# Normalising half of the attention probabilities on VectorE instead of GpSimd

## The chip, the core and the metric

One core of a Trainium2 chip runs the whole kernel. The metric is device time in microseconds, from the first to the last instruction and a little around them; the time before is 3039.15 us, the median of three runs (3035.19 to 3050.45).

## The reference

A transformer block over 128 sequences of 128 tokens with 256 features: self-attention, cross-attention to a context of the same shape, and a gated feed-forward layer, each behind a LayerNorm and with a residual. Queries, keys, values and the attention weights are rounded to 8 bits; there are 16 heads of 16 features. Cut to what matters here:

```python
sim = einsum('bhid,bhjd->bhij', _fq(q, dq, 128.0, 8), _fq(k, dk, 128.0, 8)) * SCALE
attn = softmax(sim, axis=-1)
out = einsum('bhij,bhjd->bhid', _fq(attn, dw, 0.0, 8), _fq(v, dv, 128.0, 8))
```

`_fq(attn, dw, ...)` is round(attn / dw), clipped to 0 to 255, times dw. So a softmax row becomes exp(s - max) * (1 / sum) * (1 / dw), written as a byte.

## The kernel before

**Groups, turns and steps.** Four sequences make a group; there are 32 groups. A loop takes one group a turn, in 16 steps, and works on several groups at once at different depths (self-attention of the current one, cross-attention of the one before, feed-forward of the one before that, output of an older one). Each engine has its own hand-written program of the same 16 steps (`body` in each engine's block); the engines meet only through semaphores, and each works strictly in its own order. `JOBS` lists the matrix jobs of each step: transposes of a normalised input (`ctxT`, `ln1T`, `ln2T`, `ln3T`), projections (`q1`, `k1`, `v1`, `q2`, `k2`, `v2`), output projections (`wo1`, `wo2`) and the feed-forward layer (`gate`, `up`, `down`). They share three PSUM banks in turn.

**Halves.** In each step one half of a sequence's attention, 8 of its 16 heads, enters the pipeline. Steps 0 to 7 are the eight halves of the four sequences in self-attention, 8 to 15 those of the cross-attention. An even step is the first half of a sequence, an odd one its second half, and everything a half needs has two buffers, `r = t % 2`. The text calls the half that belongs to step t "half t" or simply t0 to t15. A half passes through these stations:

1. TensorE, one or two steps ahead: scores into PSUM tile `S` (L533). It waits until the exponentials of the half two before have been read from there (`exp_done`).
2. VectorE, one step ahead: `row_max` (L747, 8 heads x 128 columns at once), then `max_shift` (L754).
3. ScalarE, in step t: `exps` (L597), eight instructions of 128x128, one for each head, into `ex`. They wait for the shift and until the half two before, in the same buffer, is normalised. `ACT_SUMS[t]` says for how many of the two quarters (4 heads each) ScalarE also makes the row sums, by an accumulator; the profile shows each as an own ACTIVATION_READ_ACCUMULATOR.
4. VectorE, in step t+1: `row_sum` (L771) for the heads that ScalarE did not sum, then late residual additions, then `sum_inverse` (L779), the reciprocal.
5. GpSimd, in step t+1: `normalise` (L952), eight instructions of 128x128, float in, byte out. The bytes go into the lower half of each 16-bit word of `pn` (so with a stride of two bytes); read as float16 the small integer is a tiny number, which L604 scales back.
6. SP, in step t+2: one transposing DMA from `pn` to `pt` (L375), in the order of the halves.
7. TensorE, at the end of step t+2: the products with v (L549), after the step's jobs.

**The order on VectorE.** In a step: `row_sum` of the half before; late jobs (residual additions of the step before); `sum_inverse` of the half before; `row_max` of the next half; some jobs (for the transposes: `hq_lo` or `hf_lo`, L804); `max_shift` of the next half; casts of q and k (L791 to L794); the other jobs; LayerNorm statistics (L875, L880) at the end of steps 0, 3 and 4.

**The order on GpSimd.** In a step: `normalise` of the half before; then, in steps 1, 4 and 5, `ln_rstd` (four small instructions, L963 to L968), and in steps 4, 12 and 15 an addition of a bias over 128x1024 (L971).

**Semaphore.** One semaphore `norm_done` counts normalised halves; SP waits for n+1, ScalarE and VectorE for n-1 (the half two before).

Of the kernel before, what the change touches and what calls it, by code (L numbers as in the profile page):

```python
# [27 lines left out]
I8, U8, U16, I32 = mybir.dt.int8, mybir.dt.uint8, mybir.dt.uint16, mybir.dt.int32  # L28
ALU = mybir.AluOpType
# [3 lines left out]
P = 128  # L33
# [9 lines left out]
SCALE = DH ** -0.5  # L43
STEPS = 16
LOOP = 10
ACT_SUMS = (2, 2, 2, 2, 1, 1, 1, 0, 1, 1, 1, 0, 1, 1, 1, 2)


JOBS = [
# [105 lines left out]
def build(nc, a, out):  # L155
    ctx = ExitStack()
    with ctx:
# [3 lines left out]
        def sem(name):  # L161
            return ctx.enter_context(nc.semaphore(name))
# [68 lines left out]
        emptied = [sem(f"emptied{b}") for b in range(NL)]  # L231
        scores_done = sem("scores_done"); pv_done = sem("pv_done")
        max_done = sem("max_done"); shift_done = sem("shift_done"); exp_done = sem("exp_done")
        total_done = sem("total_done"); inv_done = sem("inv_done"); norm_done = sem("norm_done")
        pt_in = [sem(f"pt_in{r}") for r in range(2)]; o_done = sem("o_done")
        hi_done = {k: sem(f"{k}_hi") for k in ("ctxT", "ln1T", "ln2T", "ln3T")}
        bn_done = [sem(f"bn_done{s}") for s in (1, 2, 3)]
# [22 lines left out]
        def wait(eng, s, value):  # L260

            if not isinstance(value, int) or value > 0:
                eng.wait_ge(s, value)
# [72 lines left out]
        def _(sp):  # L336
# [31 lines left out]
            def turn(it, t):  # L368
                n, r = it.duo(t), t % 2

                sp.wait_ge(norm_done, n + 1)
                sp.sem_inc(sp_waited, 1)
                wait(sp, pv_done, n - 1)
                sp.sem_inc(sp_waited, 1)
                sp.dma_start_transpose(pt[:, r, :, :], pn[:, r, :].bitcast(F16)).then_inc(pt_in[r], 16)  # L375
# [206 lines left out]
        def _(act):  # L582
# [5 lines left out]
            def exps(it, t, q):  # L588

                n, r, att = it.duo(t), t % 2, t // 8  # L590
                if q == 0:
                    act.wait_ge(shift_done, n + 1)

                    wait(act, norm_done, n - 1)
                for h in range(4 * q, 4 * q + 4):
                    kw = {"accum_out": total[:, r, h:h + 1]} if q >= 2 - ACT_SUMS[t] else {}
                    last = act.activation(ex[:, r, h * P:(h + 1) * P], S[:, 2 * r + q, (h % 4) * P:(h % 4 + 1) * P],  # L597
                                          ACT.Exp, bias=shift[:, r, h:h + 1], scale=scale_reg[att], **kw)
                last.then_inc(exp_done, 1)
# [67 lines left out]
        def _(dve):  # L667
# [105 lines left out]
            def sum_inverse(it, t):  # L773
                n, r = it.duo(t), t % 2
                if ACT_SUMS[t] < 2:
                    dve.wait_ge(total_done, total_count(it, t))

                wait(dve, norm_done, n - 1)
                dve.reciprocal(inv_total[:, r, :], total[:, r, :]).then_inc(inv_done, 1)  # L779

            def cast(it, kind, arg):

# [120 lines left out]
            def body(it):  # L903
                for t in range(STEPS):
                    b1, t1 = it.back(t - 1)
                    if b1.has_duo(t1):
                        row_sum(b1, t1)
                    for j in b1.step_jobs(t1):
                        if late(b1, t1, *j):
                            job(b1, *j)  # L910
                    if b1.has_duo(t1):
                        sum_inverse(b1, t1)

                    f, ft = it.ahead(t + 1)
                    if f.has_duo(ft):
                        row_max(f, ft)
                    jobs = [j for j in it.step_jobs(t) if not late(it, t, *j)]
                    turns = 2 if jobs and jobs[0][0].endswith("T") else 0
                    if t % 2 and jobs and jobs[0][0] == "wo1":
                        turns = 1  # L920
                    for j in jobs[:turns]:
                        job(it, *j)
                    if f.has_duo(ft):
                        max_shift(f, ft)
                    for kind, arg in b1.step_jobs(t1):
                        if kind in ("q1", "k1", "q2", "k2"):
                            cast(b1, kind, arg)
                    for j in jobs[turns:]:
                        job(it, *j)
                    layer_norms(it, t)  # L930
# [5 lines left out]
        def _(pool):  # L936
# [6 lines left out]
            def normalise(it, t):  # L943

                n, r, att = it.duo(t), t % 2, t // 8
                pool.wait_ge(inv_done, n + 1)

                wait(pool, pt_in[r], unit(it, t) * 16)
                pool.sem_inc(pool_waited, 1)
                low = pn[:, r, :].bitcast(U8).rearrange("p (h k b) -> p h k b", k=P, b=2)  # L950
                for h in range(8):
                    last = pool.tensor_scalar(low[:, h, :, 0], ex[:, r, h * P:(h + 1) * P],  # L952
                                              inv_total[:, r, h:h + 1], inv_delta[:, 4 * att + 3:4 * att + 4],
                                              ALU.mult, ALU.mult)
                last.then_inc(norm_done, 1)

            def ln_rstd(it, st, g):

# [15 lines left out]
            def body(it):  # L974
                i = it.i
                for t in range(STEPS):
                    b1, t1 = it.back(t - 1)
                    if b1.has_duo(t1):
                        normalise(b1, t1)
                    if t == 1 and it.has(-1):  # L980
                        ln_rstd(it, 1, i - 1)
# [42 lines left out]
```

## Time and profile before

| | |
|---|---|
| median of 3 runs | 3039.15 us |
| the profiled execution | 3049.39 us |
| its span (first to last instruction) | 3047.6 us |
| mean granted TensorE clock | 0.960 of full speed |
| instructions | 65749 |

The page of the profile gives each engine's busy time; "waits" lists who waited for whom; the "timeline" lists one engine's instructions in order, neighbours of one kind merged, with the idle time in front and what ended it in brackets. TensorE is PE, its weight load PEld, VectorE DVE, ScalarE ACT, GpSimd POOL. A number such as L952 is a line of the kernel before.

### The profile page before, as it was taken

The page shows a single profiled execution, that of the slowest core. Times are in us where ns is not written, and L with a number is a line of the kernel's source. Part 1 is how long each engine was busy: PE and PEld are TensorE (multiplying, and loading weights), DVE is VectorE, ACT ScalarE, POOL GpSimd, SP SyncE. Part 2 cuts the span into 40 slices and gives each one's busy share as a digit, 9 for nine tenths or more (in the row PEclk, how much of TensorE's full clock was granted, in tenths as well). Part 3 has the DMA queues.
Part 4 walks back from the last instruction along what each step waited for, and adds up shares of the span by engine and source line. Part 5 has one row for each costly group of instructions (what it writes and reads, how often), then busy time and mean ns, then how long its engine had stood idle before and what let it go on. Part 6 is the DMA issues. An engine that isn't in the chain of part 4 may idle for free.

```text
span 3047.6 us, 65749 instructions
## 1 busy us (share of the span) xinstructions
PE 2627.2 (86%) x16476; PEld 1967.5 (65%) x16476; DVE 2104.5 (69%) x4384; ACT 2195.6 (72%) x8062; POOL 2250.0 (74%) x4582
## 2 busy tenths in 40 slices
PE   2567988898988998888899888888988888898888
PEld 2345666666666666666666666666666666666666
DVE  3477777777777777777777777777777777777652
ACT  0467777777777777877777787777778777777752
POOL 0478787777878777787877778787777878777741
PEclk9778999999999999999999999999999999999999
DMA  3233233333333333333333333333333333333311
GB/s 88 49 67 67 63 78 73 72 67 76 70 66 73 77 70 70 76 70 67 73 77 70 70 76 70 66 73 77 70 69 74 69 70 70 77 70 69 63 35 28
DMA packets 617875, 209.88 MB, mean 69 GB/s; under 512 B 548304, under 2 KB 617296, under 8 KB 617296
## 3 DMA queue, kind: packets, MB, share of 16 engines
q1 hardware_dynamic: 617552, 207.06, 32.1%
q14 instruction: 301, 2.47, 0.3%
q8 instruction: 22, 0.36, 0.1%
HBM read 55.99 MB, written 16.78 MB: 24 GB/s over the span
## 4 chain that ended last, share of the span: by engine, by line
PE 40%; ACT 15%; POOL 14%; issue 12%; DVE 10%; DMA 7%; DVEq 1%; SPq 1%; POOLq 0%; ACTq 0%
PE L L452 18%; PE L L473 13%; POOL pn L952 12%; ACT ex L597 9%; DMA pt<-pn 7%; PE L L444 4%; ACT L597 3%; PE S L533 2%; DVE negmax L747 2%; PE O L549 2%; ACT h L632 2%; DVE bn L875 1%; DVE total L771 1%; POOL rstd L966 1%; ACT hq_hi L612 1%
## 5 line engine op out<-in xcount | busy, mean ns | idle before, releaser
L952 POOL TENSOR_SCALAR pn<-ex,inv_total,inv_delta 128x128 uint8<-128x128 f32 x4096 | 1858.8, 476 | 598.4 <-DVE inv_total L779 584.4
L597 ACT ACTIVATE ex<-S,shift 128x128 f32<-128x128 f32 x4096 | 1309.7, 397 | 399.6 <-POOL pn L952 388.3
L747 DVE TENSOR_REDUCE negmax<-S 128x8 f32<-128x1024 f32 x512 | 616.4, 1204 | 260.7 <-PE S L533 255.8
L597 ACT ACTIVATION_READ_ACCUMULATOR ex<-S,shift 128x1 f32 x2432 | 567.3, 233 | 0.0
L473 PE MATMUL L<-w,y 128*128 128x256 f32 x2048 | 491.3, 395 | 3.4 <-DVE xb L849 1.7
L473 PEld LDWEIGHTS L<-w,y 128*128 128x128 f32 x2048 | 404.7, 202 | 61.9 <-DVE xb L849 3.1
L452 PE MATMUL L<-hf_hi,w_hi 128*128 128x512 f32 x1024 | 434.5, 424 | 0.8 <-DVE y L844 0.8
L452 PE MATMUL L<-hf_lo,w_hi 128*128 128x512 f32 x1024 | 405.9, 396 | 0.0
L452 PE MATMUL L<-hf_hi,w_lo 128*128 128x512 f32 x1024 | 404.7, 395 | 0.0
L533 PE MATMUL S<-km,qb 32*128 32x256 bf16 x2048 | 210.1, 283 | 164.9 <-ACT ex L597 143.2
L549 PE MATMUL O<-pt,vp 128*32 128x128 f16 x4096 | 217.0, 227 | 133.4 <-DMA pt<-pn 129.7
L771 DVE TENSOR_REDUCE total<-ex 128x4 f32<-128x512 f32 (+1 forms) x352 | 272.3, 773 | 70.5 <-ACT ex L597 70.5
L549 PEld LDWEIGHTS O<-pt,vp 128*32 128x32 bf16 x4096 | 124.9, 97 | 296.0 <-DMA pt<-pn 166.9
L473 PE MATMUL L<-wo,o 128*128 128x256 f32 x1024 | 286.2, 403 | 0.6 <-ACT o L604 0.6
L844 DVE SCALAR_TENSOR_TENSOR y<-L,ff_bias,gelu 128x512 f32<-128x512 f32 x256 | 185.6, 743 | 87.7 <-PE L L452 87.3
L533 PEld LDWEIGHTS S<-km,qb 32*128 32x128 bf16 x2048 | 59.6, 93 | 281.5 <-ACT ex L597 205.5
L622 ACT ACTIVATE q<-L,qk_bias 128x512 int8<-128x512 f32 x192 | 132.0, 714 | 150.5 <-PE L L452 150.5
L452 PEld LDWEIGHTS L<-hf_hi,w_hi 128*128 128x128 f32 x1024 | 193.2, 189 | 62.6 <-issue 20.3
L625 ACT ACTIVATE gelu<-L,ff_bias 128x512 f32<-128x512 f32 x256 | 169.9, 687 | 87.8 <-PE L L452 87.1
L452 PEld LDWEIGHTS L<-hf_hi,w_lo 128*128 128x128 f32 x1024 | 192.9, 188 | 47.4
L452 PEld LDWEIGHTS L<-hf_lo,w_hi 128*128 128x128 f32 x1024 | 193.5, 189 | 40.3
L473 PEld LDWEIGHTS L<-wo,o 128*128 128x128 f32 x1024 | 184.3, 194 | 38.8 <-issue 8.2
(98 smaller groups left out, 4231.3 us busy)
## 6 DMA issues: line engine op xcount, KB each, us to landing
xin<-in_x SPq DMA_DIRECT2D x32, 512.0 KB, 3.8
xr<-in_x SPq DMA_DIRECT2D x32, 512.0 KB, 3.8
xin<-in_ctx SPq DMA_DIRECT2D x32, 512.0 KB, 3.9
out<-xb SPq DMA_DIRECT2D x64, 256.0 KB, 2.2
pt<-pn SPq DMA_TRANSPOSE x512, 3.1
ex<-in_ff_w SPq DMA_DIRECT2D x2, 1024.0 KB
w<-in_ff_w SPq DMA_DIRECT2D x1, 1024.0 KB, 7.4
ex<-in_a_wq SPq DMA_DIRECT2D x2, 256.0 KB
```

What stands on the lines that cost most here:

```text
L444: last = pe.transpose(L[it.bank(kind, c)][:, s * P:(s + 1) * P], src[:, s, c * P:(c + 1) * P], ident_f[:, :])
L452: last = pe.matmul(dst, w(x, c), h(y, c), start=n == 0, stop=n == 3 * blocks - 1)
L473: last = pe.matmul(dst, h(c), w(c), start=c == 0, stop=c == blocks - 1)
L533: last = pe.matmul(S[:, p, c * 256:(c + 1) * 256].rearrange("p (h k) -> p h k", h=2), qb[att][rows, c, s * P:(s + 1) * P], km[att][rows, c ...
L549: last = pe.matmul(O[32 * p:32 * p + 32, c * P:(c + 1) * P], vp[att][:, s, par, 4 * c + p, :], pt[:, r, 4 * q + 2 * c + par, :], start=par ...
L597: last = act.activation(ex[:, r, h * P:(h + 1) * P], S[:, 2 * r + q, (h % 4) * P:(h % 4 + 1) * P], ACT.Exp, bias=shift[:, r, h:h + 1], sca ...
L622: act.activation(q8[:, st, k % 2, :], L[bank][:, :], ACT.Identity, bias=bias).then_inc(emptied[bank], 1)
L625: act.activation(gelu[:, arg % 4, :], L[bank][:, :], ACT.Gelu, bias=ff_bias[:, FB + arg:FB + arg + 1]).then_inc(emptied[bank], 1)
L747: dve.tensor_reduce(negmax[:, r, :], heads(S[:, 2 * r:2 * r + 2, :].rearrange("p a n -> p (a n)")), AX.X, ALU.max, negate=True).then_inc(m ...
L771: dve.tensor_reduce(total[:, r, 0:m], heads(ex[:, r, 0:m * P]), AX.X, ALU.add).then_inc(total_done, 1)
L844: dve.scalar_tensor_tensor(out=y[:, arg, :], in0=L[bank][:, :], scalar=ff_bias[:, arg:arg + 1], in1=gelu[:, arg % 4, :], op0=ALU.add, op1= ...
L952: last = pool.tensor_scalar(low[:, h, :, 0], ex[:, r, h * P:(h + 1) * P], inv_total[:, r, h:h + 1], inv_delta[:, 4 * att + 3:4 * att + 4], ...
```

## The change

Second halves (odd t) are normalised by VectorE, with one scalar_tensor_tensor of 128x1024: `ex` times 1/delta times the reciprocal, which is read as a tensor that repeats each head's value 128 times. It stands in VectorE's order right behind `sum_inverse`, in front of `row_max`, and waits for the reciprocal just issued and for the transpose that read the same half of `pn` before. First halves stay on GpSimd. `norm_done` becomes two semaphores, one for each buffer, counted by sequences (`unit`). `ACT_SUMS` changes in steps 5, 7, 9, 11 and 13, where ScalarE now makes all eight row sums.

```diff
-ACT_SUMS = (2, 2, 2, 2, 1, 1, 1, 0, 1, 1, 1, 0, 1, 1, 1, 2)
+ACT_SUMS = (2, 2, 2, 2, 1, 2, 1, 2, 1, 2, 1, 2, 1, 2, 1, 2)
...
-        total_done = sem("total_done"); inv_done = sem("inv_done"); norm_done = sem("norm_done")
+        total_done = sem("total_done"); inv_done = sem("inv_done")
+        norm_done = [sem(f"norm_done{r}") for r in range(2)]
...
-                sp.wait_ge(norm_done, n + 1)
+                sp.wait_ge(norm_done[r], unit(it, t) + 1)
...
-                    wait(act, norm_done, n - 1)
+                    wait(act, norm_done[r], unit(it, t))
...
-                wait(dve, norm_done, n - 1)
+                wait(dve, norm_done[r], unit(it, t))
                 dve.reciprocal(inv_total[:, r, :], total[:, r, :]).then_inc(inv_done, 1)
+
+            def normalise(it, t):
+
+                n, r, att = it.duo(t), t % 2, t // 8
+                dve.wait_ge(inv_done, n + 1)
+
+                wait(dve, pt_in[r], unit(it, t) * 16)
+                dve.sem_inc(dve_waited, 1)
+                low = pn[:, r, :].bitcast(U8).rearrange("p (h k b) -> p h k b", k=P, b=2)
+                dve.scalar_tensor_tensor(out=low[:, :, :, 0], in0=heads(ex[:, r, :]),
+                                         scalar=inv_delta[:, 4 * att + 3:4 * att + 4],
+                                         in1=inv_total[:, r, :].unsqueeze(2).to_broadcast([P, 8, P]),
+                                         op0=ALU.mult, op1=ALU.mult).then_inc(norm_done[r], 1)
...
                         sum_inverse(b1, t1)
+                        if t1 % 2:
+                            normalise(b1, t1)
...
-                last.then_inc(norm_done, 1)
+                last.then_inc(norm_done[r], 1)
...
-                    if b1.has_duo(t1):
+                    if b1.has_duo(t1) and t1 % 2 == 0:
                         normalise(b1, t1)
```

## Rows read from the trace of the kernel before

**Rows 1.** The page: busy time of each engine, share of the span, instructions
```profile
PE 2627.2 (86%) x16476; PEld 1967.5 (65%) x16476; DVE 2104.5 (69%) x4384; ACT 2195.6 (72%) x8062; POOL 2250.0 (74%) x4582
```
**Rows 2.** Waits: who waited, for whom, us in total, times, longest
```profile
PE S L533 <- ACT ex L597: 143.2, 132, 3.7
...
PE O L549 <- DMA pt<-pn: 129.7, 92, 4.3
```
**Rows 3.** Timeline of PE, 1642 to 1692: start, us, instruction [idle before]
```profile
1652.03 0.39 PE L533 MATMUL S<-km,qb 32*128 32x256 bf16 x4 [0.51 <-DVE km L794]
...
1672.75 0.39 PE L533 MATMUL S<-km,qb 32*128 32x256 bf16 x4 [0.86 <-ACT ex L597]
...
1679.00 0.57 PE L549 MATMUL O<-pt,vp 128*32 128x128 f16 x8 [2.91 <-DMA pt<-pn]
...
1680.04 1.97 PE L444 MATMUL L<-ident_f,h 128*128 128x128 f32 x8
...
1685.71 0.40 PE L533 MATMUL S<-km,qb 32*128 32x256 bf16 x4
```
**Rows 4.** Timeline of PE, 1590 to 1645
```profile
1603.56 1.06 PE L444 MATMUL L<-ident_f,h 128*128 128x128 f32 x8 [1.38 <-ACT h L632]
...
1608.01 0.39 PE L533 MATMUL S<-km,qb 32*128 32x256 bf16 x4
...
1630.26 0.39 PE L533 MATMUL S<-km,qb 32*128 32x256 bf16 x4 [0.95 <-ACT ex L597]
```
**Rows 5.** Windows: length, busy PE, PEld, DVE, ACT, POOL (count), PEclk, DMA, GB/s
```profile
1679.00:1683.00 4.00, 4.00 (x24) 3.25 (x25) 2.64 (x8) 2.70 (x9) 3.68 (x10) 0.57 0.48 113
```
**Rows 6.** Timeline of POOL, 1640 to 1692
```profile
1638.85 2.41 POOL L971 TENSOR_TENSOR xb<-x,bias_row 128x1024 f32<-128x1024 f32 x1
...
1666.21 3.48 POOL L952 TENSOR_SCALAR pn<-ex,inv_total,inv_delta 128x128 uint8<-128x128 f32 x8 [1.38 <-DVE inv_total L779]
...
1671.75 7.72 POOL L952 TENSOR_SCALAR pn<-ex,inv_total,inv_delta 128x128 uint8<-128x128 f32 x16
```
**Rows 7.** Timeline of DVE, 1642 to 1692
```profile
1660.18 0.43 DVE L838 TENSOR_TENSOR x<-L,xb 128x256 f32<-128x256 f32 x1 [2.49 <-PE L L473]
...
1665.01 0.38 DVE L880 BATCH_NORM_AGGREGATE mv<-bn 128x2 f32<-128x6 f32 x4 [0.16 <-DVE bn L875]
...
1665.71 0.19 DVE L779 RECIPROCAL inv_total<-total 128x8 f32<-128x8 f32 x1
...
1667.03 0.26 DVE L754 TENSOR_SCALAR shift<-negmax,score_scale 128x8 f32<-128x8 f32 x1
1668.06 0.42 DVE L838 TENSOR_TENSOR x<-L,xb 128x256 f32<-128x256 f32 x1 [0.77 <-PE L L473]
1668.40 0.19 DVE L779 RECIPROCAL inv_total<-total 128x8 f32<-128x8 f32 x1
```
**Rows 8.** Groups by form: instruction xcount | busy us, mean ns of one | idle before
```profile
L707 DVE TENSOR_TENSOR w_lo<-ex,w_hi 128x2048 fp32r<-128x2048 f32 x2 | 4.6, 2292 | 0.1
...
L707 DVE TENSOR_TENSOR k_lo<-ex,k_hi 128x512 fp32r<-128x512 f32 x2 | 1.4, 692 | 0.1
```
**Rows 9.** Timeline of ACT, 1642 to 1692: first and last of eight, then h
```profile
1669.79 0.37 ACT L597 ACTIVATE ex<-S,shift 128x128 f32<-128x128 f32 x1 [1.53 <-POOL pn L952]
...
1672.21 0.40 ACT L597 ACTIVATE ex<-S,shift 128x128 f32<-128x128 f32 x1
...
1673.29 2.12 ACT L632 ACTIVATE h<-xa,offset,rstd 128x256 f32<-128x256 f32 x4
```
**Rows 10.** Timeline of ACT, 1590 to 1645: eight exponentials without sums
```profile
1631.45 2.25 ACT L597 ACTIVATE ex<-S,shift 128x128 f32<-128x128 f32 x8
```
**Rows 11.** Timeline of DVE, 1590 to 1645
```profile
1626.69 0.67 DVE L771 TENSOR_REDUCE total<-ex 128x4 f32<-128x512 f32 x1
...
1639.89 1.40 DVE L754 TENSOR_SCALAR shift<-negmax,score_scale 128x8 f32<-128x8 f32 x1
```
**Rows 12.** Timeline of POOL, 1590 to 1645
```profile
1624.10 3.47 POOL L952 TENSOR_SCALAR pn<-ex,inv_total,inv_delta 128x128 uint8<-128x128 f32 x8 [7.81 <-DVE inv_total L779]
```

## The prediction

> **What bounds the kernel now.** I read the page first, then the waits, then the engines' timelines over one turn of the loop (one group of four sequences, from about 1590 to 1679 us; the others repeat it). TensorE is busy for 86% of the span, no other engine for more than 74% [rows 1]: no engine is full, so the order of the work decides. What TensorE loses shows in the waits: 143.2 us for exponentials (it may not write new scores over scores still being read) and 129.7 us for transposed probabilities [rows 2]. Its timeline says where: the largest idle piece of a turn is 2.91 us, in front of the products of half t1, which wait for that half's transpose; behind it the eight transposes take 1.97 us [rows 3], where the same eight take 1.06 us in another step [rows 4]. The row of windows explains this: over 1679 to 1683 the granted clock averages 0.57, so most of that stretch ran at 1.2 GHz and not at 2.4 [rows 5]. That half is late because GpSimd works in order: it normalises t0 from 1666.21 for 3.48 us, then makes a LayerNorm's rstd, and starts on t1 only at 1671.75 [rows 6], though VectorE had its reciprocal at 1668.40 [rows 7].
>
> So the profile offers 2.91 us and the slow clock behind it, per group. The question is what VectorE's queue and the chain of exponentials leave of that.
>
> **The new instruction.** No row shows it. The nearest is a tensor_tensor of two SBUF float inputs: 692 ns for 512 columns, 2292 for 2048 [rows 8], which is 1.04 ns a column and 1.225 us for 1024; with a second operation I take 1.25. A lower end is 0.75 us (if it ran near twice the rate), an upper one 2.3 us (if bytes written with a gap between them went at half rate). Ahead of it VectorE waits for its own reciprocal, about 0.16 us as aggregation waits for its statistics [rows 7]. So each second half puts 1.4 us into VectorE's queue, ahead of the next row maximum. Its other wait (the transpose that last read the same half of pn) is over long before, at no cost.
>
> **The row sums.** Eight exponentials with sums take 1669.79 to 1672.61, or 2.82 us [rows 9]; eight without take 2.25 [rows 10]. A sum on ScalarE costs 0.07 us. The change moves 28 of them per group: at most 0.57 us more in a step, in t7 and t11 right in front of the gates, where ScalarE then waits for TensorE; I put them at 0 (end: 0.5 us per group if that cover is short). VectorE loses a reduction of 0.67 us [rows 11] in t5, t9 and t13 and twice that in t7 and t11; in t1, t3 and t15 it loses nothing.
>
> **GpSimd** loses 8 of 16 halves per group, 3.48 us each. Nothing there was full, so this alone is worth nothing except where a first half or an rstd starts sooner. No DMA is added. SP still issues transposes in order, so a second half that is ready early waits behind the first one; that hides the early finish, but t1's only has to be there when TensorE comes.
>
> **Path through the turn.** In t13 VectorE gains 1.4 and sheds 0.67: +0.7 us. Behind it come the row maximum of t15 and then the key casts, on which TensorE's scores of t0 wait already (0.51 us idle at 1652.03 [rows 3]), so TensorE is 0.7 later. VectorE then waits for TensorE anyway (2.49 us before 1660.18 [rows 7]), so this is not added twice. In t15, with no sum shed, the new instruction comes before the row maximum of t1, and from 1660.18 to the reciprocal of t0 at 1665.71 VectorE waits for no other engine: row maximum, hq_lo, shift, statistics, aggregation (its own 0.16 us) [rows 7]. That reciprocal moves from 1665.71 by 0.7 + 1.4 = 2.1 us to 1667.8. GpSimd's t0 moves from 1666.21 to 1668.3 and would end at 1671.8.
>
> Now t1's new instruction: from the reciprocal of t0, VectorE needs 1.9 us (2.69 in [rows 7], less 0.77 of waiting for TensorE) to that of t1, so it starts at about 1670.1, when GpSimd has done four of its eight pieces. **Do the two exclude each other?** A VectorE tensor_scalar that met GpSimd's 2.41 us bias add at 1638.85 [rows 6] took 1.40 us [rows 11] and not 0.26 [rows 7]: it stood until GpSimd was through. This is another kind of instruction, so the ends are 0 and the whole 1.25 us; I take the whole, since the only row of a meeting shows exclusion. GpSimd's t0 then ends at 1673.1. The Trainium skill ("SBUF — State Buffer", Who interferes with whom) says that a VectorE instruction with two SBUF inputs contends with a GpSimd instruction that reads SBUF, and that the later one blocks fully. No run here shows this for two inputs; by that rule it is the 1.25 us case, and without the rule the case of none stays open.
>
> The exponentials of t2 start when GpSimd has ended t0: 1673.2 instead of 1669.79 [rows 9]. From there ScalarE is in order: 2.82 us of exponentials to 1676.0, 2.80 us until h is normalised (1672.61 to 1675.41 [rows 9]) to 1678.8, exponentials of t3 to 1681.6. TensorE's scores of t5 need those; with 0.45 us for scores and handing over, the transposes that began at 1680.04 [rows 3] begin at 1682.05: +2.0. TensorE idles earlier (before the scores of t4, which waited 0.86 us and now wait over 3), and a half-clock stretch behind that idleness falls into work that has to wait for t3 anyway. From the transposes on it runs at full clock, 1603.56 to 1608.01 = 4.45 us [rows 4] instead of 1680.04 to 1685.71 = 5.67 [rows 3]: -1.2. Net: +0.8 us.
>
> In t8 and t9 a second meeting: without the sum at 1626.69 [rows 11] the new instruction for t9 starts at about 1627.05, while GpSimd is in the seventh of its eight pieces for t8 (from 1624.10, 0.434 us each [rows 12]). The eighth stands for 1.25 us; the exponentials of t10 wait for it, and TensorE's scores of t12 wait for these already (0.95 us at 1630.26 [rows 4]). Cost: +1.25. The other meetings (t6 with t7, t10 with t11) end where ScalarE waits for the gates, and I put them at 0.
>
> **Sum:** 0.8 + 1.25 = 2.05, about 2.1 us per group, 32 groups: +67 us on the profiled execution's 3049.39, or 3116. The median of the runs shown is 10 us below that execution, so I give 3106 us.
>
> **Rivals.** (a) *No exclusion.* The t9 term goes, t0 ends at 1671.8 and the transposes begin at 1680.75: +0.7 - 1.2 = -0.5 us per group, -16 us, 3023 us. For: no row has two SBUF inputs beside GpSimd. Against: the tensor_scalar's row. (b) *The wait goes and nothing replaces it.* VectorE takes the new instruction in where it waits for TensorE, and t2 starts on time. Even then the scores of t5 wait for ScalarE: 1675.41 + 2.82 + 0.45 = 1678.7, that is -1.35, and with the clock -2.55 us per group, -82 us, 2957 us; no more is to be had at this place. For: VectorE idles 31% of the span. Against: it does not idle between 1660.18 and the reciprocal of t0, the chain that matters. (c) *The new instruction is slow*, 2.3 us: one more microsecond in t13, in t15 and in each of the two meetings, +4 us on the 2.1, so +195 us, 3234 us. It decides from about 1.6 us up. For: its output skips every second byte, which no VectorE row shows. Against: GpSimd writes the same pattern in 0.434 us per 128 columns, without a visible penalty.
>
> **Chances.** The forecast 0.50; (a) 0.20; (b) 0.15; (c) 0.15, of which about a third at the upper end. 0.5% is 15 us, about what a measurement of this kernel can tell from no change. (a) lies right at that bound, so half of it counts as faster, half as same; a forecast with only one meeting costing anything adds 0.05 to same. Faster 0.25, same 0.15, slower 0.60. The range leaves out most of (b) and the upper part of (c): 2985 to 3175 us. The forecast's own range is 3060 to 3150, from one meeting half paid to both with the 0.5 us of ScalarE on top.
>
> **What would show it.** In the profile after: the new instruction at 1.2 to 1.3 us alone and longer beside GpSimd, or GpSimd pieces of over 1.5 us beside it (the exclusion); the reciprocal of t0 about 2 us later against the products of t15; no wait of TensorE for t1's transpose, but one of over 3 us for exponentials in front of the scores of t4 and one in front of those of t5; GpSimd below 50% busy. I am wrong if TensorE's waits for exponentials do not grow, if GpSimd's pieces keep their length beside the new instruction, or if VectorE still waits for TensorE in front of the row maximum of t1.

## The result, and the profile after

The change made the kernel slower: 3199.0 us median (3197.24 to 3200.48, four runs) against 3040.24 for the kernel before beside it, a ratio of 1.0518 (95% interval 1.049 to 1.0545), +159 us where +67 was forecast and 3175 was the range's upper end. The direction was right, the size was not. One run below was slower than the others of its kernel, the profiled one of the padded kernel with t3 back on GpSimd (3213.82 us; without it the median is 3152.83 and not 3154.79), so its trace is left out of the tables.

The page of the kernel after (busy time; then the groups of the new instruction and of what is left of GpSimd's, with mean ns) answers to [rows 1]. Line numbers are the new kernel's:

```profile
PE 2701.9 (84%) x16476; PEld 2010.8 (63%) x16476; DVE 2311.2 (72%) x4480; ACT 2264.3 (71%) x8958; POOL 1485.4 (46%) x2534
...
L968 POOL TENSOR_SCALAR pn<-ex,inv_total,inv_delta 128x128 uint8<-128x128 f32 x2048 | 1058.1, 536 | 1412.8 <-DVE inv_total L780 1364.3
...
L790 DVE SCALAR_TENSOR_TENSOR pn<-ex,inv_delta,inv_total 128x1024 uint8<-128x1024 f32 x256 | 367.5, 1436 | 61.9 <-DVE inv_total L780 60.5
```

TensorE is *busier* by 75 us with the same instructions: more of its work ran at the half clock. GpSimd lost a third of its busy time and waits for VectorE instead. The waits (who, for whom, us, times, longest) answer to [rows 2]:

```profile
ACT ex L598 <- POOL pn L968: 414.6, 131, 4.7
...
PE S L534 <- ACT ex L598: 249.1, 167, 4.5
...
ACT ex L598 <- DVE shift L755: 158.4, 93, 4.9
...
PE L L445 <- ACT h L633: 54.1, 32, 2.8
...
PE L L474 <- DVE xb L863: 40.2, 32, 1.4
...
PE O L550 <- DMA pt<-pn: 26.6, 42, 3.5
```

The wait for transposes fell from 129.7 to 26.6 us, as meant; that for exponentials grew from 143.2 to 249.1. ScalarE's wait for the shift, 10.3 us in the kernel before, is 158.4, and TensorE waits for `xb`, which cost it 1.7 us before. TensorE's timeline over the turn shows where:

```profile
1614.68 0.39 PE L534 MATMUL S<-km,qb 32*128 32x256 bf16 x4 [1.96 <-ACT ex L598]
...
1637.23 0.39 PE L534 MATMUL S<-km,qb 32*128 32x256 bf16 x4 [0.95 <-DVE km L808]
...
1659.92 0.39 PE L534 MATMUL S<-km,qb 32*128 32x256 bf16 x4 [3.03 <-ACT ex L598]
...
1662.92 1.91 PE L474 MATMUL L<-wo,o 128*128 128x256 f32 x4
1664.76 0.41 PE L550 MATMUL O<-pt,vp 128*32 128x128 f16 x8
1665.43 0.40 PE L534 MATMUL S<-km,qb 32*128 32x256 bf16 x4 [0.26 <-ACT ex L598]
1665.76 1.09 PE L445 MATMUL L<-ident_f,h 128*128 128x128 f32 x8
...
1670.24 0.39 PE L534 MATMUL S<-km,qb 32*128 32x256 bf16 x4
...
1671.45 0.47 PE L453 MATMUL L<-hq_hi,q_hi 128*128 128x512 f32 x1 [0.48 <-DVE hq_lo L818]
...
1675.87 1.13 PE L474 MATMUL L<-wo,o 128*128 128x256 f32 x4 [1.40 <-DVE xb L863]
...
1679.26 1.94 PE L445 MATMUL L<-ident_f,h 128*128 128x128 f32 x8 [1.60 <-ACT h L633]
```

These rows answer to [rows 3] and, the first and the last ones, to [rows 4]. The scores of t12 (1614.68) and of t0 (1637.23) wait longer than before. The products at 1664.76 no longer wait, and the transposes behind them run at full clock (1.09 us, before 1.97). But the scores of t4 (1659.92) wait 3.03 us, and behind the scores of t6 (1670.24) stand waits of 0.48, 1.40 and 1.60 us that answer to a single one of 1.38 before [rows 4]. The rows of windows, with the granted clock third from the end, show two half-clock stretches where there was one:

```profile
1661.40:1664.80 3.40, 3.40 (x15) 2.56 (x15) 2.58 (x7) 3.40 (x17) 3.23 (x7) 0.50 0.23 75
1665.40:1670.20 4.80, 4.77 (x28) 3.90 (x28) 4.38 (x12) 3.77 (x15) 2.40 (x3) 1.00 0.29 55
1678.50:1685.30 6.80, 6.04 (x19) 5.17 (x20) 4.81 (x8) 5.20 (x19) 3.88 (x7) 0.50 0.41 77
```

VectorE's timeline (t1's and t3's new instructions, then the shift of t5) and GpSimd's (t0, then the bias addition) answer to [rows 6, 7]:

```profile
1654.34 1.40 DVE L790 SCALAR_TENSOR_TENSOR pn<-ex,inv_delta,inv_total 128x1024 uint8<-128x1024 f32 x1 [0.25 <-DVE inv_total L780]
...
1667.69 1.29 DVE L790 SCALAR_TENSOR_TENSOR pn<-ex,inv_delta,inv_total 128x1024 uint8<-128x1024 f32 x1 [0.24 <-DVE inv_total L780]
...
1671.22 1.85 DVE L755 TENSOR_SCALAR shift<-negmax,score_scale 128x8 f32<-128x8 f32 x1
```

The first line's instruction falls among the eight GpSimd pieces of the first line here, the shift into the addition of the second:

```profile
1652.48 4.45 POOL L968 TENSOR_SCALAR pn<-ex,inv_total,inv_delta 128x128 uint8<-128x128 f32 x8 [6.23 <-DVE inv_total L780]
...
1670.67 2.37 POOL L987 TENSOR_TENSOR xb<-xa,bias_row 128x1024 f32<-128x1024 f32 x1 [0.21 <-issue]
```

The eight took 3.48 us before, the shift 0.26.

**Where the time went.** Cutting every turn at the starts of TensorE's scores gives this table (means of 24 turns, worked out from the two traces; us per turn: length, of it TensorE idle, of it at half clock):

```
                        before              after           change   predicted
scores t15 to t6    37.92  4.57  3.84   37.46  4.34  3.70   -0.46     +0.8
scores t6  to t8    11.09  1.38  0.00   15.39  3.41  4.69   +4.30      0
scores t8  to t15   40.15  3.12  0.00   41.59  3.88  0.85   +1.44     +1.25
whole turn          89.16  9.07  3.84   94.45  11.63 9.24   +5.29     +2.05
```

Idle time grew by 2.56 us, and half-clock time by 5.40, which costs about half of itself (the eight transposes take 1.97 us at the lower clock and 1.09 at the higher): 2.56 + 2.70 = 5.26, the whole change. The forecast missed by 4.30 us in the stretch from t6 to t8; up to the scores of t6 it was 1.26 too high.

### The profile page after: what moved, and what is told of

Read it like the earlier page. It is cut to its first block, busy times and chain, and to the rows that moved or that the text cites. A ratio compares the mean times of both kernels' runs of the same rounds, so it can differ in the third digit from the quotient of the medians.

```text
span 3198.7 us, 64632 instructions
## 1 busy us (share of the span) xinstructions
PE 2701.9 (84%) x16476; PEld 2010.8 (63%) x16476; DVE 2311.2 (72%) x4480; ACT 2264.3 (71%) x8958; POOL 1485.4 (46%) x2534
## 4 chain that ended last, share of the span: by engine, by line
PE 39%; ACT 18%; DVE 14%; issue 11%; POOL 10%; DMA 6%; DVEq 1%; SPq 0%; POOLq 0%; ACTq 0%
PE L L453 19%; PE L L474 13%; ACT ex L598 10%; POOL pn L968 10%; DMA pt<-pn 5%; DVE negmax L748 3%; PE L L445 3%; DVE bn L889 3%; ACT L598 2%; PE O L550 2%; DVE shift L755 2%; PE S L534 2%; ACT h L633 2%; DVE hq_lo L818 2%; ACT q L623 1%
## 5 line engine op out<-in xcount | busy, mean ns | idle before, releaser
L598 ACT ACTIVATE ex<-S,shift 128x128 f32<-128x128 f32 x4096 | 1387.5, 402 | 573.7 <-POOL pn L968 414.6
L968 POOL TENSOR_SCALAR pn<-ex,inv_total,inv_delta 128x128 uint8<-128x128 f32 x2048 | 1058.1, 536 | 1412.8 <-DVE inv_total L780 1364.3
L598 ACT ACTIVATION_READ_ACCUMULATOR ex<-S,shift 128x1 f32 x3328 | 810.5, 244 | 0.0
L474 PE MATMUL L<-w,y 128*128 128x256 f32 x2048 | 498.5, 400 | 3.4 <-DVE xb L863 1.7
L453 PE MATMUL L<-hf_hi,w_hi 128*128 128x512 f32 x1024 | 443.5, 433 | 3.8 <-ACT gelu L626 2.2
L534 PE MATMUL S<-km,qb 32*128 32x256 bf16 x2048 | 206.8, 279 | 282.3 <-ACT ex L598 249.1
L790 DVE SCALAR_TENSOR_TENSOR pn<-ex,inv_delta,inv_total 128x1024 uint8<-128x1024 f32 x256 | 367.5, 1436 | 61.9 <-DVE inv_total L780 60.5
L474 PE MATMUL L<-wo,o 128*128 128x256 f32 x1024 | 316.7, 437 | 39.1 <-DVE xb L863 38.5
L474 PEld LDWEIGHTS L<-wo,o 128*128 128x128 f32 x1024 | 199.4, 213 | 91.6 <-DVE xb L863 50.6
L550 PE MATMUL O<-pt,vp 128*32 128x128 f16 x4096 | 219.8, 229 | 28.4 <-DMA pt<-pn 26.6
L755 DVE TENSOR_SCALAR shift<-negmax,score_scale 128x8 f32<-128x8 f32 x512 | 178.0, 348 | 11.7
```

Source lines behind the costliest of these rows:

```text
L453: last = pe.matmul(dst, w(x, c), h(y, c), start=n == 0, stop=n == 3 * blocks - 1)
L474: last = pe.matmul(dst, h(c), w(c), start=c == 0, stop=c == blocks - 1)
L534: last = pe.matmul(S[:, p, c * 256:(c + 1) * 256].rearrange("p (h k) -> p h k", h=2), qb[att][rows, c, s * P:(s + 1) * P], km[att][rows, c ...
L550: last = pe.matmul(O[32 * p:32 * p + 32, c * P:(c + 1) * P], vp[att][:, s, par, 4 * c + p, :], pt[:, r, 4 * q + 2 * c + par, :], start=par ...
L755: dve.tensor_scalar(shift[:, r, :], negmax[:, r, :], score_scale[:, t // 8:t // 8 + 1], None, ALU.mult).then_inc(shift_done, 1)
L790: dve.scalar_tensor_tensor(out=low[:, :, :, 0], in0=heads(ex[:, r, :]), scalar=inv_delta[:, 4 * att + 3:4 * att + 4], in1=inv_total[:, r, ...
```

## The experiments

Eighteen kernels; "after" and "before" name the two kernels. Ratios are to the kernel before beside each run, whose median lay between 3034.98 and 3047.05 us; so differences between the times of different kernels can be off by some us. Three questions: what does the exclusion cost; which instruction makes t6 to t8 long; which form of the change pays.

**1. Exclusion.** First the new instruction was moved behind the next row maximum, then its second input was taken from PSUM.

```diff
-                        if t1 % 2:
-                            normalise(b1, t1)
...
                     if f.has_duo(ft):
                         row_max(f, ft)
+                    if b1.has_duo(t1) and t1 % 2:
+                        normalise(b1, t1)
```

> The changed kernel, with VectorE's normalisation behind the next row maximum instead of in front of it. It is the partner of the next run. All theories: the row maximum comes 1.4 us sooner, but the shift, which ScalarE waits for, no sooner: 3180 to 3215 us.

Measured: 3100.97 us, 1.0202 (1.0185 to 1.0219), 98 us below after and below the expected range. I had underrated the place.

```diff
-                                         in1=inv_total[:, r, :].unsqueeze(2).to_broadcast([P, 8, P]),
+                                         in1=heads(S[:, 2 * r:2 * r + 2, :].rearrange("p a n -> p (a n)")),
```

> The run before, with the new instruction's second tensor read from PSUM (the next half's scores) instead of the reciprocals in SBUF: it leaves out the division by the row sums of second halves. Same length of the instruction, but one SBUF input. If two SBUF inputs are what excludes GpSimd, no GpSimd piece is longer than 0.9 us any more and GpSimd's eight pieces beside it take 3.5 us and not 4.5. Theory A: 1.0 us per turn at t0 and up to 1.0 at t8 go, 30 to 60 us faster than its partner. Theory B: over 100 us faster. Theory C: within 15 us of its partner.

Measured: 3024.61 us, 0.9961 (0.9947 to 0.9975), 76 us less than its partner, between theories A and B. (Second halves are multiplied by scores here instead of by the reciprocal of their sums.) GpSimd's timeline shows the eight pieces for t0 that the new instruction for t1 meets. With two SBUF inputs (the first edit alone):

```profile
1695.02 4.50 POOL L968 TENSOR_SCALAR pn<-ex,inv_total,inv_delta 128x128 uint8<-128x128 f32 x8 [5.94 <-DVE inv_total L780]
```

With one in PSUM (both edits):

```profile
1653.28 3.46 POOL L968 TENSOR_SCALAR pn<-ex,inv_total,inv_delta 128x128 uint8<-128x128 f32 x8 [5.94 <-DVE inv_total L780]
```

The instruction itself is 1.28 and 1.27 us. The 4.50 and the 3.46 us are the same in all 24 turns of the tables below. So the second SBUF input is what makes GpSimd stand; taking it away is worth 76 us in this order.

**2. The bias addition.** The shift of t5 ends with GpSimd's addition. That addition cut into four instructions:

```diff
-                return pool.tensor_tensor(dst[:, :, :], src[:, :, :], bias_row[:, n, :].unsqueeze(1).to_broadcast([P, GS, D]),
-                                          ALU.add)
+                for s in range(GS):
+                    last = pool.tensor_tensor(dst[:, s, :], src[:, s, :], bias_row[:, n, :], ALU.add)
+                return last
```

> The changed kernel with GpSimd's bias additions of 128x1024 (2.4 us) made as four of 128x256. The shift of t5 took 1.85 us beside such an addition, and ScalarE waited 3.9 us for it. If that meeting is a cause of the loss between the scores of t6 and t8, VectorE waits for 0.6 us at most: 1.2 us per turn less and with it most of the second half-clock stretch, 3199 - 32 x (1.2 to 3) = 3100 to 3160. If the place of t3's normalisation alone is the cause, within 15 us of 3199.

Measured: 3137.08 us, 1.0318 (1.0299 to 1.0337), 62 us below after, as expected; every shift in the trace of that turn is 0.21 to 0.41 us.

> The kernel after with both edits: the new instruction behind the next row maximum, and GpSimd's bias additions in four pieces. Alone they took 98 and 62 us off. Theory A (both remove the same delay, the shift of t5 that comes too late): little is added to the first, 3080 to 3105 us. Theory B (they are separate, since the other bias additions meet other instructions): nearly the sum, 3035 to 3065 us.

Measured: 3071.03 us, 1.0106 (1.0092 to 1.0121), 30 us below the first edit alone: between the two theories, so they overlap by half.

**3. Is it t3?** My first reading was that t3's instruction, ahead of the row maximum of t5, makes that shift late.

```diff
+ON_DVE = (1, 5, 7, 9, 11, 13, 15)
...
-                        if t1 % 2:
+                        if t1 in ON_DVE:
                             normalise(b1, t1)
...
-                    if b1.has_duo(t1) and t1 % 2 == 0:
+                    if b1.has_duo(t1) and t1 not in ON_DVE:
                         normalise(b1, t1)
```

> The changed kernel, with half t3 normalised on GpSimd as before. Theory A (place): the loss sits in two stretches of VectorE's queue, and the larger one is the new instruction for t3, which holds up the row maximum and shift of t5; from the scores of t6 to those of t8 the changed kernel needs 4.3 us per turn more than the kernel before (and most of its second half-clock stretch lies there). Without t3 these 4.3 us go: 3199 - 32 x 4.3 = about 3060 us, and one half-clock stretch of 3.4 us per turn is left. Theory B (exclusion): the loss is GpSimd standing still beside the new instruction; t3 meets no normalisation on GpSimd, so the time stays within 3180 to 3200. Theory C (load: VectorE has 1.4 us more in each of eight places, each costs alike): an eighth goes, about 3180.

Measured: 3250.42 us, 1.0693 (1.0676 to 1.0711): slower than after. Its waits show why that tells little of t3: VectorE stands up to 2.2 us once a turn with nothing that it waits for (us in total, times, longest).

```profile
DVE xb L864 <- issue: 56.9, 27, 2.2
```

And the page's row of the queue that loads instructions (packets, MB, share) has 299 packets where after has 164:

```profile
q14 instruction: 299, 2.45, 0.2%
```

Its loop began nine instructions earlier in VectorE's program (883 instead of 892, counted in the trace). Twelve empty ones ahead of the loop (start at 895) were to undo that:

```diff
+            for _ in range(12):
+                dve.sem_inc(dve_waited, 1)
```

> The run t3_pool once more, with twelve empty instructions on VectorE ahead of its loop, so that the loop starts where that of the changed kernel starts (instruction 895 instead of 883). In t3_pool VectorE stood 2.1 us once a turn with nothing to wait for, at a time when instructions were being loaded; the changed kernel does not load VectorE's loop again in every turn. If loading was the cause, that wait and the 5 extra loads per turn are gone. Then theory A (the place of t3 costs 4.3 us per turn between the scores of t6 and t8) gives 3060 to 3100 us; the two other theories 3170 to 3200. If the wait stays, the cause is something else and the run is near 3250.

Measured: 3154.79 us, 1.037 (1.0351 to 1.0389); 164 loads, no such stall. That is 96 us for twelve empty instructions, and 44 for t3, less than theory A gave and more than the others. Of the other experiments, all but the next one and one control start their loop at 892 to 920 and have 163 to 166 loads.

> The changed kernel, with halves t15 and t1 normalised on GpSimd as before. Theory A: the idle time before the scores of t4 falls from 3.0 to about 0.9 us, but the wait for the transpose of t1 and the slow clock behind it come back; from the scores of t15 to those of t6 the changed kernel was 0.5 us per turn shorter than the kernel before, so this run is 0 to 20 us slower than the changed kernel if t3's cost stays (3200 to 3220), and well under 3150 only if t3 was late because of t1. Theory B: one of the two costly meetings (t0 with t1, 1.0 us) goes: 3199 - 32 = 3167. Theory C: a quarter goes, about 3160.

Measured: 3217.27 us, 1.0584 (1.0566 to 1.0602), with 300 loads and a stall of the same kind (up to 1.9 us a turn, ahead of a reciprocal), so the time says little. The traces of both kernels tie the stall to the loads: in all 27 turns of each that have one, a load starts between 0.15 us before and 0.48 us after VectorE stops, and VectorE goes on 1.72 to 1.98 us after the start of that load. Its stretches still tell something: t6 to t8 took 11.13 us, as before, though t3 stood ahead of the row maximum.

> The kernel after, with only the new instruction for t3 moved behind the next row maximum. Theory A (t3's place ahead of the row maximum of t5 is what the prediction left unpriced, and the 98 us of the move of all eight are mostly t3's): 3095 to 3130 us, and t6 to t8 shorter by 2 us per turn. Theory B (the places of the others carry it): 3165 to 3200 us.

Measured: 3216.72 us, 1.0558 (1.0536 to 1.058): no gain at all.

> The kernel after, with all new instructions but that of t3 moved behind the next row maximum. Theory A: 3165 to 3200 us, with t6 to t8 as long as in the kernel after. Theory B: 3095 to 3130 us.

Measured: 3130.7 us, 1.0272 (1.0253 to 1.0291). Both came out on the rival's side, a little above its ranges: **my reading fell**. The chain of waits (start, us, what) of the kernel with only t3 moved shows why. With t3's instruction behind the row maximum, it still stands in front of the shift and of everything else VectorE has to do (the chain counts 0.18 us of its 1.28):

```profile
1665.75 0.43 DVE x L853
...
1669.44 0.18 DVE pn L791
...
1670.63 1.28 DVE hq_lo L819 x2
1671.91 1.21 DVE shift L756
...
1675.78 0.20 DVE inv_total L781
```

The shift ends at 1673.12 us, with GpSimd's bias addition (1670.73 to 1673.09) again. t6 to t8 did get 1.8 us shorter, and what follows got 1.5 longer (t8 to t15 43.06 us instead of 41.59).

**4. Built up from before.** Old sums, and one, two or three halves on VectorE, ahead of the row maximum:

> The kernel before, with only t1 normalised on VectorE, ahead of the row maximum, as in the kernel after (t1 behind it gave 3004 us). Theory A (the place of t1 is hidden, since the row maximum of t3 and its shift have time): 2998 to 3015 us. Theory B (t1 ahead of the row maximum already hands a delay on to the exponentials of t3 and the scores of t5): 3025 to 3070 us.

Measured: 3030.45 us, 0.9941 (0.9924 to 0.9959): 18 us *faster* than before (0.59%), in the range of theory B; the place ahead of the row maximum costs t1 some 19 us (0.9877 behind it, below).

> The kernel before, with only t3 normalised on VectorE, ahead of the row maximum, and 28 empty instructions ahead of the loop as in the kernel with t1 alone. Theory A (t3 makes the delay by itself): t6 to t8 longer by 2 to 4.3 us per turn, 3100 to 3175 us. Theory B (it does so only on top of what t1 and t0 hand on): 3035 to 3070 us.

Measured: 3031.03 us, 0.9947 (0.9929 to 0.9966): t3 alone costs nothing (theory B).

> The kernel before, with t15 and t1 normalised on VectorE, ahead of the row maximum, old sums, empty instructions ahead of the loop. Both theories: TensorE waits about 3 us for exponentials ahead of the scores of t4 and no longer for the transpose of t1. Theory A (the stretch from t6 to t8 grows only where t3's instruction meets this lateness): t6 to t8 at most 12.5 us per turn (11.1 in the kernel before), 3030 to 3075 us. Theory B (the lateness does it alone): t6 to t8 13.5 us or more, 3090 to 3160 us.

Measured: 3096.24 us, 1.0198 (1.0181 to 1.0215); t6 to t8 13.11 us: the time of theory B, the stretch between the two. t15 turns the gain of t1 into a loss; t15 alone was not run.

> The same with t3 as the third half on VectorE. Theory A: t6 to t8 from 14 to 15.5 us per turn, 3110 to 3180 us. Theory C (the other five halves or the moved sums have to be there): t6 to t8 at most 12.5 us, 3040 to 3090 us.

Measured: 3130.13 us, 1.0311 (1.0294 to 1.0329), t6 to t8 14.29 us, as theory A had it: t3 adds 34 us on top of t15 and t1.

> The changed kernel with the row sums divided between VectorE and ScalarE as before the change. Theory A: 4.5 us per turn of reductions come back to VectorE, in t5, t7, t9, t11 and t13; only t5, t9 and t13 lie near a place where TensorE waits for VectorE, and ScalarE is relieved of 2 us: 3200 to 3235 us. Theory C (VectorE's load as such): 3199 + 32 x 4.5 = 3340. Were the sums on ScalarE the cause of the loss, it would fall below 3150.

Measured: 3226.48 us, 1.0605 (1.0585 to 1.0625), inside the expectation: moving the sums is worth 27 us. The other five halves add 3.41 us a turn to the last kernel (92.16 to 95.57), and the half-clock time goes from 6.83 to 13.65 us, whose half is 3.41: that is about all of it (idle time grew by 0.55 us).

**What goes with the length of t6 to t8** is how late the exponentials of t5 start against TensorE's scores of t6 (the first column, start less start; means of 24 turns from the traces, us; the two kernels with t3 back on GpSimd and the two padded controls are left out; the stall of the kernel with t15 and t1 back lies outside this stretch):

```
                              exponentials of t5    scores t6 to t8   of it half clock
before                             -1.90                 11.09             0.00
t15 and t1 back on GpSimd          -1.75                 11.13             0.00
only t1                            -1.38                 11.27             0.28
behind, PSUM                       -0.69                 11.09             0.00
only t3                            -0.59                 11.12             0.00
only t1, behind                    -0.13                 11.93             0.00
only t1 behind, bias in four       +0.89                 13.29             2.70
behind, bias in four               +1.06                 12.62             0.14
t15, t1                            +1.09                 13.11             0.14
bias in four                       +1.33                 12.74             0.00
behind                             +1.68                 13.31             0.57
only t3 behind                     +2.10                 13.60             0.43
the other seven behind             +2.55                 14.58             2.70
after                              +2.78                 15.39             4.69
t15, t1, t3                        +2.85                 14.29             2.28
after, old sums                    +2.91                 15.98             6.83
```

Up to -0.59 next to nothing happens; from there the stretch is 0.8 to 2.5 us longer up to +2.1, and four of the five kernels with over 2 us of half clock lie above +2.5. Single turns part more sharply than these means. Of the 456 turns in nineteen traces, 170 have the exponentials at -0.54 us or earlier, and all but three of these take 11.3 us or less (the three, 11.8); the other 286 have them at +0.31 or later and take 11.8 us or more, all but three over 12.3. None lies between. The kernel with only t1, behind, has turns of both kinds with the same program: eleven near -1.0 take 11.1 us, thirteen near +0.6 take 12.6. The cover that ends there stands in the trace of before, in ScalarE's timeline over the same step as [rows 4]:

```profile
1599.37 0.69 ACT L622 ACTIVATE q<-L,qk_bias 128x512 int8<-128x512 f32 x1 [1.47 <-PE L L452]
1600.77 0.69 ACT L622 ACTIVATE q<-L,qk_bias 128x512 int8<-128x512 f32 x1 [0.71 <-PE L L452]
1601.35 2.06 ACT L632 ACTIVATE h<-x,offset,rstd 128x256 f32<-128x256 f32 x4
```

Behind the exponentials of t5, ScalarE has 1.47 us before q (1.78 in the mean of the 24 turns), and TensorE already waits for the h behind it (1.38 us, 1603.56 in [rows 4]). -1.90 + 1.78 = -0.12, in the gap where the turns part. That it is this cover is argued from ScalarE's order; no run changed the cover by itself. In after, the wait is in front of the exponentials instead, and q follows without one:

```profile
1673.11 0.37 ACT L598 ACTIVATE ex<-S,shift 128x128 f32<-128x128 f32 x1 [3.90 <-DVE shift L755]
...
1675.87 1.30 ACT L623 ACTIVATE q<-L,qk_bias 128x512 int8<-128x512 f32 x2
1677.01 2.11 ACT L633 ACTIVATE h<-x,offset,rstd 128x256 f32<-128x256 f32 x4
```

The chain of waits of after joins the two places. It leads from the reciprocal of t0 to the late transposes:

```profile
1651.97 0.20 DVE inv_total L780
...
1653.34 3.60 POOL pn L968 x6
1657.17 3.17 DMA pt<-pn
1660.38 0.41 PE O L550 x8
...
1663.12 1.72 PE L L474 x4
1664.87 0.44 DVE x L852
1665.42 1.42 DVE bn L889 x4
...
1668.89 1.22 DVE negmax L748
...
1671.30 1.78 DVE shift L755
1673.11 0.87 ACT ex L598 x5
...
1677.50 1.63 ACT h L633 x3
...
1679.26 1.94 PE L L445 x8
```

t0 is late on GpSimd, its transposing DMA and products are late, the projection behind them (`wo`) runs at half clock, VectorE's residual waits for it, and from there VectorE works with pauses of no more than 0.24 us, t3's 1.29 us instruction and the blocked shift included, until ScalarE can go on. VectorE's lateness also reaches TensorE directly: in the mean of the 24 turns, of the three waits between t6 and t8, 0.40 us is for `hq_lo`, 1.39 for `xb`, and 1.59 for h, where before there was only the one for h (1.38). The chain goes through h, which comes last.

**5. Controls and a better version.** Does the padding itself gain or lose anything?

> The kernel before, with 37 empty VectorE instructions ahead of its loop, so that the loop starts at VectorE instruction 895 as in the kernel with t1 alone behind the row maximum. Loads of instructions per turn should go from 10 to 5. Theory A (reloads are seen only where they fall into a busy stretch; before shows no stall by them): 3030 to 3048 us, no difference. Theory B (before pays for its reloads as the kernel with t3 back on GpSimd did, 96 us of it): 2945 to 3020 us, and then the 35 us that t1 behind the row maximum gained over the kernel before are the padding's.

Measured: 3035.9 us, 0.9994 (0.9986 to 1.0003), 166 loads instead of 301: nothing.

> The kernel after, with 80 empty VectorE instructions ahead of its loop, which then starts at 972 and should lie across four loaded blocks instead of three. Theory A (a loop over four blocks is loaded anew every turn, and in the kernel after VectorE is on the chain): loads per turn go from 5 to 10, a stall of about 2 us per turn shows on VectorE with nothing that it waits for, 3240 to 3300 us. Theory B (the stall of the kernel with t3 on GpSimd came of something else): 3190 to 3210 us.

Measured: 3204.82 us, 1.0552 (1.0537 to 1.0568). Loads rose to 300 as expected, but no stall shows and the time hardly moved: theory A's loads with theory B's time. So loading by itself need not cost anything; with the stall ahead of `xb`, in the stretch that is late, it went with 96 us. What decides whether VectorE stands for a load stays open.

> The kernel before, with only half t1 on VectorE, behind the row maximum of t3, and the old row sums (the loop on VectorE starts at 895 by empty instructions). If the wait for t1's transpose was worth having and the loss of the change came from the other seven halves, the wait of 2.9 us and most of the half-clock stretch behind it go, and the exponentials of t3 set what is left: 1 to 2.5 us per turn, 2960 to 3010 us. If the wait only moves (exponentials of t2 or t3 late by as much): within 15 us of 3039.

Against the kernel after:

```diff
-ACT_SUMS = (2, 2, 2, 2, 1, 2, 1, 2, 1, 2, 1, 2, 1, 2, 1, 2)
+ON_DVE = (1,)
+ACT_SUMS = (2, 2, 2, 2, 1, 1, 1, 0, 1, 1, 1, 0, 1, 1, 1, 2)
...
+            for _ in range(28):
+                dve.sem_inc(dve_waited, 1)
...
-                        if t1 % 2:
-                            normalise(b1, t1)
...
+                    if b1.has_duo(t1) and t1 in ON_DVE:
+                        normalise(b1, t1)
...
-                    if b1.has_duo(t1) and t1 % 2 == 0:
+                    if b1.has_duo(t1) and t1 not in ON_DVE:
                         normalise(b1, t1)
```

Measured: 3004.49 us, 0.9877 (0.986 to 0.9895): faster than both kernels, by 1.2% than the one before, and not by its padding, since that gave the kernel before nothing. Half clock falls from 3.84 to 1.56 us a turn.

> The kernel with t1 alone on VectorE, behind the row maximum, and GpSimd's bias additions in four pieces. Theory A (a shift that meets a bias addition delays the exponentials here too, 1.40 us in the kernel before): 2975 to 2998 us. Theory B (that shift is hidden here; four pieces only take GpSimd longer): 3000 to 3015 us.

Measured: 3027.49 us, 0.9969 (0.9959 to 0.9979): worse than without the second edit, against both expectations. The half-clock time rose from 1.56 to 3.41 us a turn, of which 2.70 lies between t7 and t8.

## Why the prediction was wrong

- **The new instruction, right.** 1.25 us taken, 1.28 measured alone (1.44 is the page's mean with the meetings). Its wait for the reciprocal is 0.24 us, not 0.16; an independent row maximum between the two hides it. Rival (c) falls.
- **The exclusion, right.** GpSimd's eight pieces for t0 take 4.45 us where they took 3.48, 0.97 more where 1.25 was taken. With the second input in PSUM they took 3.46. By the Trainium skill ("SBUF — State Buffer", Who interferes with whom) a VectorE instruction with two SBUF inputs contends with GpSimd's reads, one with a single such input outside the two-port modes does not; both runs agree. Rival (a) falls for this kernel; the kernel without the exclusion, in the other order, ran 3024.61 us.
- **Up to the scores of t6, right in kind.** The scores of t0 wait 0.95 us instead of 0.51 (+0.44, forecast +0.7); those of t4 wait 3.03 (forecast "over 3"); no wait for t1's transpose. From the scores of t0 to the transposes behind those of t5 the turn needs 28.53 us (1637.23 to 1665.76) instead of 28.01, so the transposes come 1.0 us later and not 2.0; from there to the scores of t6 it needs 4.48 instead of 5.67, the -1.2 of the forecast. The sum was -0.46 us a turn instead of +0.8.
- **t8 and t9, right in kind, the size by luck.** The stretch grew by 1.44 us where 1.25 was forecast. But the forecast wait, that of the scores of t12, is 1.96 us in only 14 of the 24 turns and 0.88 in the other ten, where it was 0.95 in all: +0.56 in the mean. About half of the rest is half clock, which was not forecast here: six of the turns have 3.41 us of it. In the eight turns with the longer wait and no half clock the stretch takes 41.4 us instead of 40.15, about the 1.25. With old sums it takes 40.16 us, as before, and the wait is 0.85 in all turns: it is the moved sum that lets the two meet, as worked out.
- **The sums, priced at nothing, gained 27 us**, with less half clock (13.65 to 9.24 us a turn) and 0.51 us more idle time.
- **The step that failed is "Net: +0.8 us" with nothing behind it.** The path was followed to the transposes and scores behind t3's exponentials and the lateness was let go there. It goes on: t3's own new instruction, ahead of the row maximum of t5, was not priced, nor the shift of t5 meeting the bias addition, though [rows 11] show such a meeting at 1.40 us. ScalarE's cover in front of q, 1.47 us in the turn shown and 1.78 in the mean, was never read. The exponentials of t5 came 4.7 us later against TensorE (-1.90 to +2.78), over two and a half times the cover. The stretch from t6 to t8 grew by 4.30 us, of which about 2.35 is half clock (4.69 / 2). The larger part is not t3's: the stretch goes from 11.09 us to 13.11 with t15 and t1 on VectorE, to 14.29 with t3 as well, and to 15.39 with all eight and the moved sums.
- **Meetings with the bias additions were not in the sum at all.** Cutting the additions took 62 us off. The other meetings that the prediction put at 0 (t6 with t7, t10 with t11) lie in t8 to t15, where little is left for them. And "a half-clock stretch ... falls into work that has to wait for t3 anyway" was half true: it fell on the projection that VectorE's residual waits for (0.49 us ahead of 1664.87).
- **Rival (b), that the wait goes and nothing replaces it**, is not what this change does; t1 alone, behind the row maximum, comes nearest to it with 3004 us, where it gave 2957.

Open: what brings the half clock on. In the turn shown it came behind idle time of TensorE, but t15 and t1 alone have 3.26 us idle between the scores of t7 and t8 with 0.14 us of half clock, and after has 1.62 with 4.69 (and another 1.79 idle between t6 and t7).

## What to carry to other kernels

A wait that is taken away lets its engine run ahead of the others, so the next thing to read is the cover on every engine behind that place, here some 1.8 us on ScalarE; here lateness cost next to nothing up to the cover, and beyond it, in the means, about what went beyond or more (4.30 us in the kernel after, for 2.9 beyond). So parts that are free when alone (t1: 18 us gained, t3: nothing lost) can cost much with others (t15, t1 and t3: +95 us), and moving only the half that TensorE really waits for beat moving all eight. Put an instruction that waits for its own engine's result behind an independent one, and where GpSimd works beside VectorE, give one of VectorE's two inputs a place in PSUM if it can be had.

## What the runs showed of the hardware that was not expected

- Twelve empty instructions ahead of a loop changed the time by 96 us (3250.42 to 3154.79). VectorE's loops of 306 to 330 instructions came with 163 to 166 loads of instructions (8 KB each: 2.45 MB by 299) where they start at 892 to 920, and with 299 to 301, five more a turn, where they start at 858 to 883 or at 972. Only two of the four kernels with more loads show a stall, and in these VectorE goes on 1.72 to 1.98 us after a load has started, in all 54 cases; the kernel before and its padded form run equally long.
- A small VectorE instruction can stand for most of a GpSimd addition: the shift, 128x8, took 1.85 us instead of 0.26 and ended with the addition; the new instruction took up to 3.80 us beside one, instead of 1.28.
- Half of the loss is the clock's: TensorE's busy time rose by 75 us on the same instructions, and taking idle time away did not always take half-clock time away (t1 behind with the bias in four: 8.40 us idle and 3.41 half clock a turn, against 8.55 and 1.56 without).
